# Third edge pass of a graph network: the squares of o move to GpSimd, the sums of its scalars to VectorE

## The edit

GpSimd squares o from `o_rows` three steps after ScalarE copied it there, at the head of its step and ahead of its gathers; ScalarE keeps only the copy. TensorE sums the squares one step later than before. VectorE adds the scalars of o to `o_sum`, one number for each partition, block and channel, at the end of its step; TensorE sums `o_sum` over the partitions once, after the pass.

```diff
--- before.py
+++ after.py
@@ -290,6 +290,7 @@
         scaleds = poly[:, D:2 * D].rearrange("p (s e) -> p s e", s=2)
         term = poly[:, 2 * D:4 * D].rearrange("p (s i e) -> p s i e", s=2, i=2)
         bsb = poly[:, 4 * D:8 * D].rearrange("p (s k e) -> p s k e", s=2, k=4)
+        o_sum = sb("o_sum", [P, 2, C])
         squares = sb("squares", [P, 2, 2, D])
         group_of = sb("group_of", [P, 3, T])
         group_i = sb("group_i", [P, T], I32)
@@ -389,6 +390,8 @@
         e2 |= after(e1, "own others eq sidx stats root norm relu turned ht merged add")
         e2_got, e2_out, tp_in = sems("e2_got", 4), sems("e2_out", 1), sems("tp_in", 2)
         e3 = named("e3", "chain_p m_turned mt a_done a b o_done o summed")
+        for name, early in (("squared", "act1"), ("osum", "act2")):
+            e3[name] = Signal(cnt[early].sem, cnt[early].base + S)
         e3 |= after(e2, "stats root norm relu turned ht")
         e3_got, ex_out, msg_got = sems("e3_got", 4), sems("ex_out", 4), sems("msg_got", 4)
         fs = named("fs", "chain grams grams_end products z sums var root weights bias_chain bias3")
@@ -464,7 +467,7 @@
             for t in (m_sb, rbf):
                 const(g.memset(t[:], 0.0))
             n_consts.append(n[0])
-            for t in (up_w, lin_w, sc_w, wb_w, zeros, addb, b3, bias3):
+            for t in (up_w, lin_w, sc_w, wb_w, zeros, addb, b3, bias3, o_sum):
                 const(g.memset(t[:], 0.0))
             for t in (ones[:], ones_bf[:], h2b[:, :, :, 0:1], h2[:, :, :, 0:1]):
                 const(g.memset(t, 1.0))
@@ -575,10 +578,16 @@
 
 
             def e3_step(s):
+                if s.live(8):
+                    k = s.k - 8
+                    done(pool, e3["o"], s, 8)
+                    done(pool, e3["summed"], s, 10)
+                    g.tensor_tensor(squares[:, k % 2], o_rows[:, k], o_rows[:, k], ALU.mult
+                                    ).then_inc(e3["squared"].sem, 1)
                 if s.live() and s.k >= 4:
                     gather(e3_got, s, 0, x1_tab, e3_free)
 
-            run_written_out(S, 0, e3_step)
+            run_written_out(S, 8, e3_step)
 
 
             pool.wait_ge(fs["weights"].sem, 1)
@@ -952,17 +961,14 @@
                     done(pe, e3["relu"], s, 2)
                     done(pe, e3["ht"], s, 3)
                     turn(h2[:, s.slot(2, 2), :, 1:ROW], bank[0], e3["turned"])
-                if s.live(6):
-                    done(pe, e3["o"], s, 6)
+                if s.live(7):
+                    done(pe, e3["squared"], s, 7)
                     for i in range(2):
-                        mm(bank[7][32 * i:32 * i + 1, 0:SUMS], ones[:, 0:1], squares[:, s.slot(6, 2), i, 0:SUMS],
+                        mm(bank[7][32 * i:32 * i + 1, 0:SUMS], ones[:, 0:1], squares[:, s.slot(7, 2), i, 0:SUMS],
                            start=False, stop=False)
                     for i in range(2):
-                        mm(bank[7][64 + 32 * i:65 + 32 * i, SUMS:D], ones[:, 0:1], squares[:, s.slot(6, 2), i, SUMS:D],
-                           start=False, stop=False)
-                    for i in range(2):
-                        o = o_flat[:, bass.ds(s.at(6) * (2 * D) + i * D, C)]
-                        last = mm(bank[7][0:1, D:D + C], ones[:, 0:1], o, start=False, stop=False)
+                        last = mm(bank[7][64 + 32 * i:65 + 32 * i, SUMS:D], ones[:, 0:1],
+                                  squares[:, s.slot(7, 2), i, SUMS:D], start=False, stop=False)
                     last.then_inc(e3["summed"].sem, 1)
                 if s.live(2):
                     done(pe, e3["mt"], s, 2)
@@ -988,7 +994,12 @@
                                       start=False, stop=(a == 1 and k == 1))
                     last.then_inc(e3["o_done"].sem, 1)
 
-            run(pe, S, 6, e3_step)
+            run(pe, S, 7, e3_step)
+
+
+            pe.wait_ge(e3["osum"].sem, e3["osum"].base + S)
+            for i in range(2):
+                mm(bank[7][0:1, D:D + C], ones[:, 0:1], o_sum[:, i, :], start=False, stop=False)
 
 
             mm(bank[4][:, 0:2 * P], zeros[:, 0:P], zeros[:, 0:2 * P], start=False, stop=True)
@@ -1235,9 +1246,7 @@
                 if s.live(5):
                     a = s.slot(5, 2)
                     done(act, e3["o_done"], s, 5)
-                    done(act, e3["summed"], s, 7)
                     o = o_bank[a][:].rearrange("p (k i c) -> p i k c", k=4, i=2)
-                    s_act(squares[:, a].rearrange("p i (k c) -> p i k c", k=4), o, ACT.Square)
                     nc.scalar.copy(o_flat[:, bass.ds(s.at(5) * (2 * D), 2 * D)].rearrange("p (i k c) -> p i k c", i=2,
                                                                                           k=4), o
                                    ).then_inc(e3["o"].sem, 1)
@@ -1693,8 +1702,13 @@
                     v.scalar_tensor_tensor(out=B[:, 0, :], in0=vv, scalar=cw[:, 2:3], in1=scaled, op0=ALU.mult,
                                            op1=ALU.add).then_inc(e3["b"].sem, 1)
                     one.end()
-
-            run(dve, S, 3, e3_step)
+                if s.live(6):
+                    done(dve, e3["o"], s, 6)
+                    done(dve, e3["osum"], s, 7)
+                    o = o_flat[:, bass.ds(s.at(6) * (2 * D), 2 * D)].rearrange("p (i d) -> p i d", i=2)
+                    v.tensor_tensor(o_sum[:], o_sum[:], o[:, :, 0:C], ALU.add).then_inc(e3["osum"].sem, 1)
+
+            run(dve, S, 6, e3_step)
 
 
 
```

## The program it belongs to

```python
h = relu(layernorm(x))
x = x + gcn(src, dst, h)                        # first edge pass
h = relu(layernorm(x))                          # rows of 256: 64 scalars, 64 vectors of 3
x = x + tensor_product(src, dst, h, edge_attr)  # second and third edge pass, then all nodes

# the part of the third pass, with n = 50000 and C = 64:
A0, A1 = msg0 @ W_lin0, einsum('ncx,cd->ndx', msg1, W_lin1)
vv = sum(A1 * A1, -1)
B0 = Wc0[:,0]*A0 + Wc0[:,1]*A0*A0 + Wc0[:,2]*vv + Wc0[:,3]*A0**3 + Wc0[:,4]*A0*vv
B1 = (Wc1[:,0] + Wc1[:,1]*A0 + Wc1[:,2]*A0*A0 + Wc1[:,3]*vv)[..., None] * A1
o0, o1 = B0 @ WB0 + sc0, einsum('ncx,cd->ndx', B1, WB1) + sc1
mu   = mean(o0, 0);  var = mean((o0 - mu)**2, 0)       # over all nodes
nrm1 = mean(sum(o1 * o1, -1) / 3, 0)
n0 = (o0 - mu) * rsqrt(var + eps) * gamma0 + beta0
n1 = o1 * rsqrt(nrm1 + eps) * gamma1
```

## Baseline

| | |
|---|---|
| time, median of 3 runs | 2200.52 us (2196.07 to 2215.23) |
| the profiled execution's own time | 2184.41 us |
| its span | 2182.1 us |
| TensorE busy | 1738.3 us (80%) |
| VectorE busy | 1704.2 us (78%) |
| ScalarE busy | 1531.0 us (70%) |
| GpSimd busy | 1192.3 us (55%) |
| third edge pass, first to last square of o | 1487.3 to 1696.0 us |

### Profiler output for the unedited kernel

How to read it: one execution, slowest core, us unless ns; L and a number is a source line. 1 busy time by engine, 2 the same in 40 slices (tenths; PEclk the granted TensorE clock), 3 DMA queues, 4 the chain that set the end, 5 groups by cost and what they waited for, 6 DMA issues and landing times.

```text
span 2182.1 us, 53358 instructions
## 1 busy us (share of the span) xinstructions
PE 1738.3 (80%) x14447; PEld 1452.9 (67%) x14544; DVE 1704.2 (78%) x7602; ACT 1531.0 (70%) x3485; POOL 1192.3 (55%) x1166
## 2 busy tenths in 40 slices
PE   5976889999999878888857767749999678853685
PEld 3654777787877756666646656538888577742575
DVE  5774888999989777777748888868888799942695
ACT  3753777778777657777756666639999589841685
POOL 3104444444544557777747777764442289976211
PEclk9987999999999989999979899979999899975898
DMA  4676566666666567777736666667555499954795
GB/s 137 240 199 115 201 211 215 233 232 227 231 232 230 172 160 156 151 150 161 159 61 118 121 118 118 123 99 200 177 175 184 142 329 351 355 183 154 248 305 178
DMA packets 186260, 412.09 MB, mean 189 GB/s; under 512 B 48056, under 2 KB 73788, under 8 KB 186186
## 3 DMA queue, kind: packets, MB, share of 16 engines
q1 hardware_dynamic: 116634, 335.50, 44.5%
q0 software_dynamic: 56448, 74.95, 19.5%
q10 hardware_dynamic: 13104, 0.81, 1.6%
HBM read 207.34 MB, written 206.34 MB: 190 GB/s over the span
## 4 chain that ended last, share of the span: by engine, by line
PE 37%; issue 14%; ACT 13%; DVE 12%; POOL 9%; another core or an unknown queue 7%; DMA 5%; SPq 1%; ACTq 0%; DVEq 0%; POOLq 0%
PE bank L842 13%; PE bank L822 5%; ACT hb L1125 4%; DVE st L1388 3%; POOL big L529 3%; PE bank L982 2%; POOL msg_tab L540 2%; PE bank L972 2%; POOL x_tab L540 2%; PE bank L861 2%; PE bank L986 2%; ACT o_rows L1075 2%; PE bank L838 2%; PE bank L757 1%
## 5 line engine op out<-in xcount | busy, mean ns | idle before, releaser
L842 PE MATMUL bank<-o_rows,ht 128*128 128x256 f32 x1568 | 380.9, 383 | 22.1 <-issue 12.4
L1388 DVE BATCH_NORM_STATS2 st<-big 128x6 f32<-128x256 f32 x882 | 314.2, 410 | 81.7 <-DMA big<-x_tab,idx 60.3
L842 PEld LDWEIGHTS bank<-o_rows,ht 128*128 128x128 f32 x1568 | 301.1, 192 | 62.0 <-issue 13.0
L822 PE MATMUL bank<-ident,hb 128*128 128x128 f32 x1568 | 216.1, 282 | 126.2 <-ACT hb L1125 77.8
L495 POOL DMA_INDIRECT o_rows<-node_tab,idx x196 | 188.5, 962 | 182.2 <-DVE x1b L1468 68.8
L822 PEld LDWEIGHTS bank<-ident,hb 128*128 128x128 f32 x1568 | 180.8, 144 | 159.3 <-issue 131.1
L529 POOL DMA_INDIRECT big<-x_tab,idx x196 | 194.0, 990 | 150.0 <-issue 140.8
L1125 ACT ACTIVATE hb<-big,rs 128x256 f32<-128x256 f32 x392 | 215.1, 592 | 24.8 <-DVE rs L1411 23.8
L1086 ACT ACTIVATE hb<-big,rs 128x256 f32<-128x256 f32 x392 | 207.5, 590 | 21.6 <-DVE rs L1411 13.8
L1024 PE MATMUL bank<-fin_w,ht 128*128 128x128 f32 x1568 | 210.3, 282 | 0.0
L1024 PEld LDWEIGHTS bank<-fin_w,ht 128*128 128x128 f32 x1568 | 198.9, 199 | 2.5
(11 more groups left out here) (267 smaller groups left out, 4370.5 us busy)
## 6 DMA issues: line engine op xcount, KB each, us to landing
big<-in_x_dram SPq DMA_DIRECT2D x97, 512.0 KB
x_tab<-x1b SPq DMA_DIRECT2D x97, 512.0 KB
big<-x_tab SPq DMA_DIRECT2D x97, 512.0 KB
out_dram<-x1b SPq DMA_DIRECT2D x97, 512.0 KB
x_odd<-x1b SPq DMA_DIRECT2D x48, 512.0 KB
big<-x_odd SPq DMA_DIRECT2D x48, 512.0 KB
msg_tab<-zeros SPq DMA_DIRECT2D x50, 256.0 KB, 2.2
tpw_tab<-o_rows SPq DMA_DIRECT2D x49, 256.0 KB, 2.0
```

The lines of the kernel that those rows point to most:

```text
L822: last = nc.tensor.transpose(bank[q][:, (2 * j + k) * P:(2 * j + k + 1) * P], hb[:, s.slot(2, 2), 2 * q + j, k * P:(k + 1) * P], ident[:])
L842: last = mm(y, ht[:, q, (2 * j + k) * P:(2 * j + k + 1) * P], w_sb[:, k, :], start=False, stop=(j == 1 and k == 1))
L1388: last = v.bn_stats(st[:, k, j, :], row)
```

## A guess before measuring

TensorE, ScalarE and VectorE were taken as nearly full in the third pass, with VectorE becoming the bound. 2200.5 - 2.5 (pass) + 1 (drain) gave about 2199 us; predicted 2198 us, 8 in 10 between 2184 and 2214.

## Measured

Slower: a run takes 0.84% more time than it did.

The kernel takes 2220.67 us in the median (2202.87 to 2242.81, 32 runs), beside 2200.76 us for the kernel before (32 runs). The ratio is 1.0084, with a 95% interval of 1.0063 to 1.0104: slower by 0.84%, within 1% but clear of noise, and above the range given. Ratios here are taken over the fast runs alone, without the run of 2242.81 us, and are not quotients of the medians shown (1.0090 here).

A forecast was written before the change was run, and what follows sets the result against it.

The forecast's parts named there:

- ScalarE and TensorE are relieved, and VectorE becomes the bound: Third edge pass: ScalarE and TensorE fall to about 4.1 us a step or less; VectorE bounds at 4.39 us, from 4.44.
- VectorE's addition costs 0.29 us and fills its wait for the root: End of VectorE's step, third pass: the 0.29 us addition fills a 0.34 us wait for ScalarE's root, saving 0.05 us.
- a gain of 2.5 us in all: Third pass: 0.05 us a step saved over 49 steps, 4.44 - 0.34 + 0.29 = 4.39 us a step.
- GpSimd's square fits into its gap: Third pass: square of about 1.28 us fits the 2.2 us gap before the gathers, GpSimd then using some 3.2 of 4.4 us.
- The strongest way to slower: Third pass: GpSimd's square slows VectorE's same-memory work or holds up gathers, 0.5 us a step, 2225 us; slower: chance 0.10.
- The drain: Behind the third pass: sums run a step later and one product is left for the end, adding about 1 us.
- a cost of the new VectorE work: Rival in the run with only VectorE's part: unfillable gaps, 0.29 us a step longer, pass about 223 us; no chance given.
- a delay by the place of GpSimd's work: Rival in the constant-writing run: GpSimd's place, waits or time hold up the pass, staying about 229 us; no chance given.

## Looking back

### Why the prediction was wrong

**The main cause.** GpSimd's square of o reads SBUF for 1.04 us in each step, and VectorE's next instruction with two inputs in SBUF stands still until the square ends. The first addition of the polynomial grew from 0.29 to 0.78 us in the mean and the small multiplication by the norm from 0.145 to 0.314 us, 0.66 us a step together, on the engine that the change had made the fullest. With GpSimd writing constants for the same time in the same place, but reading nothing, the additions kept 0.29 us, the third pass took 200.8 us instead of 229.2, and the median of the kernel was 2195.63 us instead of 2220.67. So the standstill costs 28.4 us of the pass (0.58 us in each of 49 steps), and the rest of the change gives back 7.9 us (208.7 to 200.8). The 20.5 us that remain agree with the 19.9 us between the medians.

The Trainium skill, "SBUF — State Buffer", section "Who interferes with whom", says that a VectorE instruction with two SBUF inputs contends with a GpSimd instruction that reads SBUF, but not with one that only writes it; by its section "Summary: rules for kernel authors", the second of the two to issue is blocked until the first has finished. The runs agree with the first two points: the small multiplication ended 0.02 us and the addition 0.16 us behind the square's end, and writes of 0.52 us held up nothing. They agree with the third but for single steps: in one, the addition's record starts 0.18 us ahead of the square's (1567.49 and 1567.67 us) and still ends behind it (1568.88 and 1568.72 us).

**Step by step.**

- *ScalarE and TensorE are relieved, and VectorE becomes the bound.* Right in kind. With GpSimd writing in place of the square, ScalarE was busy 36.82 us of 40 instead of 39.48, and the chain of waits, which before ran through TensorE's lines alone, ran through VectorE's (30.5% of it time for which the profile shows no wait). That ScalarE and TensorE stood idle for 7.62 and 5.04 us of 40 after the whole change is not relief alone: they waited for VectorE.
- *VectorE's addition costs 0.29 us and fills its wait for the root.* Right in kind: it took 0.286 us, and the wait in front of the reciprocal fell from 8.6 to 1.1 us over 25 steps. The size for the step was off: a gain of 2.5 us in all was forecast by adding listed durations, and without GpSimd's reads the pass became 7.9 us shorter. VectorE's instructions overlap. With GpSimd writing constants, the addition started at 1606.54 us and the next instruction at 1606.74: 0.20 us from start to start, not 0.29. By an estimate from these two numbers that is 4.4 us in 49 steps, most of the 5.4 us that the forecast missed; the rest was not followed up.
- *GpSimd's square fits into its gap.* This is the step that failed. It asked whether GpSimd has the time, and it had: 24.18 us busy of 40. It put at nothing in the sum what the square does to the engine beside it, and that measured 0.58 us a step. The square itself was shorter than forecast, 1.04 us instead of 1.28.
- *The strongest way to slower.* The prediction named it: the square slows VectorE's work on the same memory by 0.5 us a step, 2225 us. It came, at 0.58 us a step and 2220.67 us; that the total is so near is in part luck, as the gain on the other side was larger than forecast too. It had been priced as an unlikely rival, with a chance of 0.10 for a loss over 1%, though VectorE's additions with two SBUF inputs stood in the profile before and would be next to GpSimd's reads in every step. The loss stayed within 1% only because the rest of the change gave back 7.9 us.
- *The drain.* About 1 us was forecast for the later sums, from no row. From the last copy of o to the last product of the sums it took 6.9 us before and 10.0 us after, 3.1 us more. It is 10.0 us also in the two other kernels in which VectorE adds up o's scalars; the reason was not followed up.

Of the rivals, a cost of the new VectorE work was refuted by making that part of the change alone (a pass of 201.3 us against 208.7), and a delay by the place of GpSimd's work by the writes in its stead. With GpSimd's square alone the pass was 226.3 us. How far the time of that kernel (ratio 1.0037, interval 1.0003 to 1.0071) lies below what its pass suggests stays open.

### What to carry to other kernels

Before work is moved to an idle GpSimd, list VectorE's instructions of that stretch that have two inputs in SBUF: each may stand still for the whole of a GpSimd instruction that reads SBUF, so time on an idle engine isn't free. In these traces this showed as an untouched VectorE instruction with a longer mean and as ends that fall together with GpSimd's, not as a wait. When several engines are near full, size each step by distances between starts, as listed durations overlap.

### What the hardware showed that was not expected

That a multiplication of 128x2 elements, 0.14 us by itself, takes 0.75 us when it starts inside GpSimd's square: the cost goes by what is left of GpSimd's instruction and not by the size of VectorE's. That multiplication began 0.31 us into the square; with GpSimd's square alone, one that began 0.05 us into it took 1.01 us. And GpSimd's product of 128x512 elements took 1.04 us where both inputs are the same rows, against 1.28 us in the last part of the kernel, where one input is a row repeated for both blocks.
